# A score block computed as two halves of 256 columns instead of one of 512

## The chip, the cores and the metric

The kernel runs on one NeuronCore of one Trainium2 chip. The metric is device time in microseconds of one execution; a kernel is run several times and the median counts. Before the change the median of three runs is 823.33 us (822.6 to 824.64).

## The reference

One layer of graph attention over 4096 nodes of 256 features, with a mean ("global") term and an own ("e") term in the softmax, then a residual and a layer norm:

```python
lK = x @ Wlk;  lV = x @ Wlv + blv;  lQ = masked_x @ Wlq
local_scores = where(adj_matrix, lQ @ lK.T * scale, -1e9)        # 4096 x 4096
max_score = max(max(local_scores, axis=1), global_scores, es)
le, ge, ee = exp(local_scores - max_score), exp(global_scores - max_score), exp(es - max_score)
denom = sum(le) + ge + ee
res = le / denom @ lV + ge / denom * gV + ee / denom * eV
out = layernorm(x + maximum(res, masked_x))
```

All inputs are fp32 and the adjacency is one byte per entry. The work is dominated by two products per row tile: scores (128 rows x 256 x 4096 keys) and weights times values (128 rows x 4096 keys x 256).

## The kernel before

The rows are worked in 32 tiles of 128. The keys are cut into 8 blocks of 512. fp32 accuracy is kept by splitting each operand into a high and a low part, and by three matmuls for each product (high x high, high x low, low x high). `three_passes` (lines 431 to 435) issues them, so almost every matmul of the trace has line L433, L434 or L435, and they are told apart by their tiles. Each matmul has a weight load of its own (PEld in the profile).

*Preparation (first 68 us).* The query and key weights are multiplied into one matrix (`a_hi`, `a_lo`), so that the scores are the masked input times `kt`, where `kt_hi` and `kt_lo` hold the transformed keys (128 partitions, 2 chunks of features, 4096 keys). `keys` computes them with matmuls of 512 columns (tiles `ps<-xs_hi,a_hi` and so on), and `values` computes `val` with matmuls of 256 columns in groups of six (`ps<-wv_hi,xs_hi`). `val` holds the high and the low part of the values beside each other.

*Main part.* TensorE's program is a row of slots, eight for each tile; slot j issues

- `scores(i, par, j)`: six matmuls of 512 columns into one of four score banks of PSUM. Stationary are the two feature chunks of the turned masked input, `mt_hi` and `mt_lo` (one pair of buffers for even and one for odd tiles, `par`), moving are 512 keys of `kt_hi` and `kt_lo`. Before the first matmul stands a wait until VectorE has emptied that bank (`s_masked`, four blocks back), and the last one signals `s_ready`.
- `weigh_values`, for the block six slots back: twelve matmuls of 256 columns (four key chunks, three passes) with the exponentiated and transposed scores `pt_hi`, `pt_lo` stationary and `val` moving. They wait for `pt_ready`, which VectorE signals.
- in slot 6 also `self_values`: six matmuls of 258 columns with `mt_hi`, `mt_lo` stationary and `we_hi`, `we_lo` moving.

The order is written out by hand, the same for all engines: VectorE (`mask_scores`, L823) adds the mask to a score block and takes the row maximum, ScalarE (L653) computes the exponentials, VectorE turns squares of 32x32 (L853), the DMA queue of SyncE carries them through memory and back so that the tile is transposed, ScalarE and VectorE split them into `pt_hi` (L664) and `pt_lo` (L860). In the last tile TensorE does the transposes itself (L553). GpSimd builds the mask (L373). The inner pairs of tiles run in a hardware loop.

Of the kernel before, what the change touches and what calls it, by code (L numbers as in the profile page):

```python
# [14 lines left out]
D = 256  # L15
C = D // P
TILES = N // P
PAIRS = TILES // 2
KEYS = 512
# [18 lines left out]
S_BANK, T_BANK, O_BANK, M_BANK, E_BANK = 0, 0, 4, 6, 6  # L38
S_BANKS = 4
# [12 lines left out]
def at_least(engine, semaphore, value):  # L52

    if not isinstance(value, int) or value > 0:
        engine.wait_ge(semaphore, value)
# [21 lines left out]
def gnn_resnorm(nc, x, adj, masked_x, wlq, wlk, wlv, blv, wgq, wgk, wgv, bgv, wes, wev, bev, out):  # L77
# [15 lines left out]
    with ExitStack() as ctx:  # L93
        def sb(name, shape, dt, where=ctx):
            return where.enter_context(nc.sbuf_tensor(name, shape, dt))
# [5 lines left out]
        kt_hi = sb("kt_hi", [P, C, N], F32R)  # L101
        kt_lo = sb("kt_lo", [P, C, N], F32R)
# [15 lines left out]
        mt_hi = [sb(f"mt_hi{k}", [P, C, P], F32R) for k in range(2)]  # L118
        mt_lo = [sb(f"mt_lo{k}", [P, C, P], F32R) for k in range(2)]
# [37 lines left out]
        ps = ctx.enter_context(nc.psum_tensor("ps", [P, 8, KEYS], F32))  # L157
# [272 lines left out]
        def _(pe):  # L430
            def three_passes(o, w_hi, w_lo, m_hi, m_lo, start, stop):

                pe.matmul(o, w_hi, m_hi, start=start, stop=False, skip_group_check=True)  # L433
                pe.matmul(o, w_hi, m_lo, start=False, stop=False, skip_group_check=True)  # L434
                return pe.matmul(o, w_lo, m_hi, start=False, stop=stop, skip_group_check=True)  # L435
# [50 lines left out]
            for r in range(C):  # L486
                for cc in range(C):
                    last = pe.matmul(ps[:, 7, r * D:(r + 1) * D], wk_t[:, cc, r * P:(r + 1) * P],
                                     wq_t[:, cc, :], start=(cc == 0), stop=(cc == C - 1))
# [42 lines left out]
            def scores(i, par, j):  # L532
                s = 2 * BLOCKS * i + BLOCKS * par + j
                if j == 0:
                    pe.wait_ge(mt_split, 2 * i + par + 1)
                if isinstance(i, int) and i == 0 and par == 0:
                    pe.wait_ge(k_split, j + 1)
                at_least(pe, s_masked, s + 1 - S_BANKS)
                for cc in range(C):
                    block_keys = slice(j * KEYS, (j + 1) * KEYS)  # L540
                    last = three_passes(ps[:, S_BANK + j % S_BANKS, :], mt_hi[par][:, cc, :],
                                        mt_lo[par][:, cc, :], kt_hi[:, cc, block_keys],
                                        kt_lo[:, cc, block_keys], cc == 0, cc == C - 1)
                last.then_inc(s_ready, 1)

            def transpose_weights(i, par, g):
# [35 lines left out]
            def slot(i, par, j):  # L582
                if exists(i):
                    scores(i, par, j)
                ti, tpar, g = behind(i, par, j, SPLIT_LAG)
                if exists(ti) and is_last(ti, tpar):
                    transpose_weights(ti, tpar, g)
                vi, vpar, g = behind(i, par, j, VALUE_LAG)
                if exists(vi):
                    weigh_values(vi, vpar, g)  # L590
                if isinstance(i, int) and i == 0 and par == 0:
                    global_key(j)
                if j == 6 and exists(i):
                    self_values(i, par)
# [394 lines left out]
```

## Time and profile before

| | |
|---|---|
| median of three runs | 823.33 us |
| the profiled execution | 824.39 us, of which 822.6 us are the span from the first to the last instruction |
| TensorE matmuls | busy 803.1 us (98%), 5224 |
| TensorE weight loads | 727.7 us (88%), 5224 |
| VectorE | 657.5 us (80%) |
| ScalarE | 338.8 us (41%) |
| GpSimd | 253.7 us (31%) |
| mean granted clock of TensorE | 0.994 |
| DMA | 170.32 MB, mean 207 GB/s |

The profile is one execution. Matmuls overlap: a matmul of 512 columns has a duration of about 0.39 us, and the next one starts after about 0.23 us. So the busy share of TensorE says that it never rests, but not how fast it goes; the cadence is read from the starts in the timeline.

### The profile page before, as it was taken

The page shows a single profiled execution, that of the slowest core. Times are in us where ns is not written, and L with a number is a line of the kernel's source. Part 1 is how long each engine was busy: PE and PEld are TensorE (multiplying, and loading weights), DVE is VectorE, ACT ScalarE, POOL GpSimd, SP SyncE. Part 2 cuts the span into 40 slices and gives each one's busy share as a digit, 9 for nine tenths or more (in the row PEclk, how much of TensorE's full clock was granted, in tenths as well). Part 3 has the DMA queues.
Part 4 walks back from the last instruction along what each step waited for, and adds up shares of the span by engine and source line. Part 5 has one row for each costly group of instructions (what it writes and reads, how often), then busy time and mean ns, then how long its engine had stood idle before and what let it go on. Part 6 is the DMA issues. An engine that isn't in the chain of part 4 may idle for free.

```text
span 822.6 us, 16982 instructions
## 1 busy us (share of the span) xinstructions
PE 803.1 (98%) x5224; PEld 727.7 (88%) x5224; DVE 657.5 (80%) x1373; ACT 338.8 (41%) x593; POOL 253.7 (31%) x295
## 2 busy tenths in 40 slices
PE   6999899999999999999999999999999999999996
PEld 5898799999999999899999999999999999999986
DVE  3777678889888888888888888888898888888864
ACT  1441344444444334444444433444444343444451
POOL 0003143323233333333223333333323333333220
PEclk9999999999999999999999999999999999999999
DMA  7211787677878787787878788786778788887731
GB/s 223 77 51 39 212 259 226 217 219 229 226 216 236 230 252 237 214 240 210 232 208 234 225 248 249 228 234 216 222 217 224 215 236 249 240 235 220 219 84 33
DMA packets 152965, 170.32 MB, mean 207 GB/s; under 512 B 46832, under 2 KB 128880, under 8 KB 152944
## 3 DMA queue, kind: packets, MB, share of 16 engines
q1 hardware_dynamic: 152944, 170.06, 71.3%
q8 instruction: 11, 0.18, 0.1%
q14 instruction: 10, 0.08, 0.0%
HBM read 100.80 MB, written 69.21 MB: 207 GB/s over the span
## 4 chain that ended last, share of the span: by engine, by line
PE 94%; DVE 2%; DMA 2%; SPq 1%; ACT 1%; issue 1%; POOL 0%; POOLq 0%; DVEq 0%; ACTq 0%
PE ps L433 31%; PE ps L435 31%; PE ps L434 31%; DMA x_in<-in_x_dram 1%; PE ps L457 1%; SPq L262 0%; PE ps L553 0%; DMA score<-spare 0%; DMA spare<-turned 0%; DVE kt_lo L761 0%; DVE pt_lo L860 0%; ACT score L653 0%; ACT pt_hi L664 0%; DVE turned L853 0%; SPq L299 0%
## 5 line engine op out<-in xcount | busy, mean ns | idle before, releaser
L373 POOL TENSOR_SCALAR score<-adj_in 128x1024 f32<-128x1024 uint8 x128 | 135.6, 1060 | 517.0 <-DVE pt_lo L860 408.9
L664 ACT ACTIVATE pt_hi<-score 128x512 fp32r<-128x512 f32 x248 | 156.3, 631 | 327.7 <-PE ps L435 319.2
L433 PE MATMUL ps<-val,pt_hi 128*128 128x256 f32 x1024 | 286.3, 280 | 4.1 <-DVE pt_lo L860 4.1
L435 PE MATMUL ps<-val,pt_lo 128*128 128x256 f32 x1024 | 284.7, 278 | 0.0
L434 PE MATMUL ps<-val,pt_hi 128*128 128x256 f32 x1024 | 284.1, 277 | 0.0
L823 DVE CUSTOM_DVE_ANT_0 score<-ps,score 128x512 f32<-128x512 f32 x256 | 173.7, 679 | 89.6 <-PE ps L435 87.3
L433 PEld LDWEIGHTS ps<-val,pt_hi 128*128 128x128 f32 x1024 | 192.5, 188 | 16.4 <-DVE pt_lo L860 5.3
L433 PE MATMUL ps<-kt_hi,mt_hi 128*128 128x512 f32 x512 | 203.0, 396 | 0.0
L435 PE MATMUL ps<-kt_hi,mt_lo 128*128 128x512 f32 x512 | 202.6, 396 | 0.0
L434 PEld LDWEIGHTS ps<-val,pt_hi 128*128 128x128 f32 x1024 | 193.2, 189 | 10.5
L434 PE MATMUL ps<-kt_lo,mt_hi 128*128 128x512 f32 x512 | 201.8, 394 | 0.0
L435 PEld LDWEIGHTS ps<-val,pt_lo 128*128 128x128 f32 x1024 | 192.5, 188 | 0.0
L860 DVE TENSOR_TENSOR pt_lo<-score,pt_hi 128x512 fp32r<-128x512 f32 x248 | 183.9, 742 | 6.6 <-ACT pt_hi L664 6.4
L853 DVE STREAM_TRANSPOSE turned<-score 128x1024 f32<-128x1024 f32 x124 | 153.8, 1241 | 21.4 <-ACT score L653 21.4
L653 ACT ACTIVATE score<-score,small 128x1024 f32<-128x1024 f32 x128 | 145.6, 1138 | 0.0
L435 PEld LDWEIGHTS ps<-kt_hi,mt_lo 128*128 128x128 f32 x512 | 96.3, 188 | 22.8
L434 PEld LDWEIGHTS ps<-kt_lo,mt_hi 128*128 128x128 f32 x512 | 97.0, 189 | 11.8
L433 PEld LDWEIGHTS ps<-kt_hi,mt_hi 128*128 128x128 f32 x512 | 96.4, 188 | 11.9
L650 ACT ACTIVATE parts<-tops,small 128x2 f32<-128x2 f32 x32 | 9.5, 296 | 94.8 <-DVE small L831 94.8
L384 POOL TENSOR_SCALAR by_bev<-bev_all,parts 128x256 f32<-128x256 f32 x32 | 40.1, 1254 | 0.0
L382 POOL TENSOR_SCALAR by_gv<-gv,parts 128x256 f32<-128x256 f32 x32 | 29.9, 934 | 15.2 <-DVE own L845 7.4
L389 POOL TENSOR_TENSOR by_gv<-by_gv,by_bev 128x256 f32<-128x256 f32 x32 | 23.6, 738 | 4.4
(88 smaller groups left out, 587.7 us busy)
## 6 DMA issues: line engine op xcount, KB each, us to landing
spare<-turned SPq DMA_DIRECT2D x124, 512.0 KB, 3.8
score<-spare SPq DMA_DIRECT2D x496, 128.0 KB, 3.9
adj_in<-in_adj_dram SPq DMA_DIRECT2D x64, 256.0 KB, 4.4
x_in<-in_x_dram SPq DMA_DIRECT2D x8, 512.0 KB, 3.8
m_in<-in_L_gnn_masked_x_dram SPq DMA_DIRECT2D x64, 64.0 KB, 3.3
fin_in<-in_L_gnn_masked_x_dram SPq DMA_DIRECT2D x32, 128.0 KB, 3.5
fin_in<-in_x_dram SPq DMA_DIRECT2D x32, 128.0 KB, 4.5
out_dram<-y SPq DMA_DIRECT2D x32, 128.0 KB, 3.4
```

What stands on the lines that cost most here:

```text
L373: gp.tensor_scalar(score[par][:, cols], adj_in[:, cols], -1.0, MASKED, ALU.add, ALU.mult).then_inc(bias_ready, 1)
L382: gp.tensor_scalar(by_gv[:], gv[:], parts[par][:, PIECES:PIECES + 1], None, ALU.mult).then_inc(gv_scaled, 1)
L384: gp.tensor_scalar(by_bev[:], bev_all[:], parts[par][:, PIECES + 1:PIECES + 2], None, ALU.mult).then_inc(bev_scaled, 1)
L389: gp.tensor_tensor(by_gv[:], by_gv[:], by_bev[:], ALU.add).then_inc(shared_ready, 1)
L433: pe.matmul(o, w_hi, m_hi, start=start, stop=False, skip_group_check=True)
L434: pe.matmul(o, w_hi, m_lo, start=False, stop=False, skip_group_check=True)
L435: return pe.matmul(o, w_lo, m_hi, start=False, stop=stop, skip_group_check=True)
L653: act.activation(score[par][:, cols], score[par][:, cols], ACT.Exp, bias=neg_max[par][:], accum_out=parts[par][:, piece:piece + 1]).then_i ...
L664: act.activation(by_squares(pt_hi[g % 2][:]), transposed(par, g, is_last(i, par)), ACT.Copy).then_inc(pt_hi_ready, 1)
L823: dve.tensor_tensor_reduce(mine, ps[:, S_BANK + j % S_BANKS, :], mine, 1.0, LOWEST, ALU.add, ALU.max, tops[par][:, 2 + j:3 + j]).then_inc( ...
L853: dve.transpose(turned[:, piece].rearrange("p b (k q) -> p k b q", q=B), score[par][:, piece_keys(piece)].rearrange("p (k b q) -> p k b q" ...
L860: dve.tensor_tensor(by_squares(pt_lo[g % 2][:]), transposed(par, g, is_last(i, par)), by_squares(pt_hi[g % 2][:].bitcast(F32)), ALU.subtra ...
```

## The change

`scores` computes the same 128 x 512 block as two halves. For each half of 256 keys it issues the six matmuls (two feature chunks, three passes) into the half's columns of the same PSUM bank. Waits and signal stay at the block's beginning and end. `D` is 256, so `KEYS // D` is 2.

```diff
                 at_least(pe, s_masked, s + 1 - S_BANKS)
-                for cc in range(C):
-                    block_keys = slice(j * KEYS, (j + 1) * KEYS)
-                    last = three_passes(ps[:, S_BANK + j % S_BANKS, :], mt_hi[par][:, cc, :],
-                                        mt_lo[par][:, cc, :], kt_hi[:, cc, block_keys],
-                                        kt_lo[:, cc, block_keys], cc == 0, cc == C - 1)
+                for h in range(KEYS // D):
+                    some_keys = slice(j * KEYS + h * D, j * KEYS + (h + 1) * D)
+                    for cc in range(C):
+                        last = three_passes(ps[:, S_BANK + j % S_BANKS, h * D:(h + 1) * D],
+                                            mt_hi[par][:, cc, :], mt_lo[par][:, cc, :],
+                                            kt_hi[:, cc, some_keys], kt_lo[:, cc, some_keys], cc == 0,
+                                            cc == C - 1)
                 last.then_inc(s_ready, 1)
```

On TensorE, one score block inside the loop stood like this between two value blocks (`ps` is PSUM; after the arrow the moving and then the stationary tile):

```order
L435 MATMUL ps<-val,pt_lo 128x256
L433 MATMUL ps<-kt_hi,mt_hi 128x512 [waits s_masked]
L434 MATMUL ps<-kt_lo,mt_hi 128x512
L435 MATMUL ps<-kt_hi,mt_lo 128x512
L433 MATMUL ps<-kt_hi,mt_hi 128x512
L434 MATMUL ps<-kt_lo,mt_hi 128x512
L435 MATMUL ps<-kt_hi,mt_lo 128x512
L433 MATMUL ps<-val,pt_hi 128x256 [waits pt_ready]
```

Now the first half of the same block on TensorE; the second half follows with six more such rows and no wait, and then the value block with its wait as before:

```order
L435 MATMUL ps<-val,pt_lo 128x256
L433 MATMUL ps<-kt_hi,mt_hi 128x256 [waits s_masked]
L434 MATMUL ps<-kt_lo,mt_hi 128x256
L435 MATMUL ps<-kt_hi,mt_lo 128x256
L433 MATMUL ps<-kt_hi,mt_hi 128x256
L434 MATMUL ps<-kt_lo,mt_hi 128x256
L435 MATMUL ps<-kt_hi,mt_lo 128x256
L433 MATMUL ps<-kt_hi,mt_hi 128x256
```

Six rows of 512 columns became twelve of 256; nothing changed its place against the value blocks, and the other engines' rows are the same.

## Rows read from the trace of the kernel before

**Rows 1.** The page: busy us, share of the span and instructions of each engine.
```profile
PE 803.1 (98%) x5224; PEld 727.7 (88%) x5224; DVE 657.5 (80%) x1373; ACT 338.8 (41%) x593; POOL 253.7 (31%) x295
```

**Rows 2.** The page: chain that ended last, shares by engine.
```profile
PE 94%; DVE 2%; DMA 2%; SPq 1%; ACT 1%; issue 1%; POOL 0%; POOLq 0%; DVEq 0%; ACTq 0%
```

**Rows 3.** Waits: who waited for whom, us in total, times, longest.
```profile
DVE score L823 <- PE ps L435: 87.3, 139, 1.6
...
PEld ps L433 <- DVE pt_lo L860: 5.3, 5, 3.2
...
PE ps L433 <- DVE pt_lo L860: 4.1, 2, 2.8
```

**Rows 4.** Windows: length, busy us (instructions) by engine, clock, DMA share, GB/s.
```profile
core 0: us, PE busy (x) PEld busy (x) DVE busy (x) ACT busy (x) POOL busy (x), PEclk, DMA share, GB/s
...
90.60:787.80 697.20, 694.42 (x4531) 629.51 (x4531) 581.13 (x1254) 294.31 (x513) 236.72 (x268) 1.00 0.80 230
```

**Rows 5.** Timeline of TensorE, one slot: start us, duration us, line, tiles.
```profile
405.78 0.39 PE L433 MATMUL ps<-kt_hi,mt_hi 128*128 128x512 f32 x1
...
407.18 0.28 PE L433 MATMUL ps<-val,pt_hi 128*128 128x256 f32 x1
407.30 0.28 PE L434 MATMUL ps<-val,pt_hi 128*128 128x256 f32 x1
...
408.43 0.28 PE L435 MATMUL ps<-val,pt_lo 128*128 128x256 f32 x1
408.55 0.39 PE L433 MATMUL ps<-kt_hi,mt_hi 128*128 128x512 f32 x1
```

**Rows 6.** Timeline of TensorE, the six 258-column matmuls of one tile.
```profile
419.61 0.28 PE L433 MATMUL ps<-we_hi,mt_hi 128*128 128x258 f32 x1
...
420.33 0.39 PE L433 MATMUL ps<-kt_hi,mt_hi 128*128 128x512 f32 x1
```

**Rows 7.** Timeline of TensorE in the preparation, 512 and then 256 columns.
```profile
61.02 0.39 PE L433 MATMUL ps<-xs_hi,a_hi 128*128 128x512 f32 x1
...
62.38 0.28 PE L433 MATMUL ps<-wv_hi,xs_hi 128*128 128x256 f32 x1
...
62.73 0.28 PE L433 MATMUL ps<-wv_hi,xs_hi 128*128 128x256 f32 x1
...
63.57 0.28 PE L434 MATMUL ps<-wv_lo,xs_hi 128*128 128x256 f32 x1
```

**Rows 8.** Line 434: duration ns least/median/most, first and last start.
```profile
L434 PE MATMUL ps<-val,pt_hi x1024: 276/276/415, 95.9 to 815.2; 128*128 128x256 f32 x171
...
L434 PE MATMUL ps<-kt_lo,mt_hi x512: 387/393/632, 68.2 to 788.3; 128*128 128x512 f32 x171
...
L434 PE MATMUL ps<-wv_lo,xs_hi x64: 281/283/415, 16.7 to 65.0; 128*128 128x256 f32 x64
...
L434 PE MATMUL ps<-we_lo,mt_hi x64: 280/283/419, 81.0 to 787.1; 128*128 128x258 f32 x64
```

**Rows 9.** Four transposes in the last tile: timeline, and group (busy us, mean ns).
```profile
799.18 0.60 PE L553 MATMUL ps<-ident,score 128*128 128x128 f32 x4
...
L553 PE MATMUL ps<-ident,score 128*128 128x128 f32 x32 | 4.8, 272 | 0.0
```

**Rows 10.** Timeline of TensorE, a slot at another time.
```profile
222.42 0.40 PE L433 MATMUL ps<-kt_hi,mt_hi 128*128 128x512 f32 x1
...
223.80 0.28 PE L433 MATMUL ps<-val,pt_hi 128*128 128x256 f32 x1
...
225.22 0.40 PE L433 MATMUL ps<-kt_hi,mt_hi 128*128 128x512 f32 x1
```

**Rows 11.** Timeline of TensorE, first 258-column matmul of three tiles.
```profile
144.79 0.28 PE L433 MATMUL ps<-we_hi,mt_hi 128*128 128x258 f32 x1
...
442.47 0.28 PE L433 MATMUL ps<-we_hi,mt_hi 128*128 128x258 f32 x1
...
786.61 0.28 PE L433 MATMUL ps<-we_hi,mt_hi 128*128 128x258 f32 x1
```

## The prediction

> **What bounds the kernel now.** I read the engine totals first, and the reader is to see there that TensorE is busy 98% of the span, with as many weight loads as matmuls [rows 1]. The chain of work that ended last says the same: 94% of it is TensorE [rows 2]. Then the list of waits: TensorE waits 4.1 us in all for VectorE's low halves of the weights, its weight loads 5.3 us, while VectorE waits 87.3 us for TensorE's score blocks [rows 3]. So nothing feeds TensorE late; what counts is how far apart the starts of its matmuls lie. The windows show one long stretch from 90.6 to 787.8 us where TensorE is busy 694.42 of 697.20 us at the full clock and VectorE 581.13 us [rows 4]. The granted clock there is 1.00, the 2.4 GHz level. Of the 256 blocks that the change touches all but the first and last few lie in this stretch.
>
> A matmul's duration says little, since the next one starts before it ends. I therefore took starts from the timeline of TensorE. In one slot of a tile, a score block (six matmuls of 512 columns) begins at 405.78, the value block (twelve of 256 columns) at 407.18 and the next score block at 408.55 [rows 5]: 1.40 us for the scores and 1.37 us for the values. Both blocks stream 3072 columns, so they are nearly the same work in two shapes. Inside the value block the starts lie (408.43 - 407.30) / 10 = 0.113 us apart [rows 5]; the score matmuls lie 1.40 / 6 = 0.233 us apart.
>
> **The change part by part.** *Removed:* per score block, six weight loads with six matmuls of 512 columns. *Added:* twelve weight loads with twelve matmuls of 256 columns. There are 32 tiles x 8 blocks = 256 score blocks, so 1536 more loads and 1536 more matmuls, and the columns streamed stay the same. *Kept:* the waits ahead of a block stand before the first half alone, and the one signal to VectorE still follows the last matmul, so the masking cannot start earlier. No DMA, no queue and no instruction of another engine moves.
>
> The whole sum is therefore the length of the new score block against 1.40 us. The trace of before has 256-column matmuls in three places, and they do not agree:
>
> - The value block: 0.113 us each. Twelve would take 1.36 to 1.37 us.
> - The six matmuls per tile for the masked input's own values, which have the same stationary tiles (the high and low part of the turned masked input) as the scores, the same group of six, and 258 columns. They start at 419.61, and what follows starts at 420.33 [rows 6]: 0.72 / 6 = 0.120 us each. Two columns are worth 2 x 0.113 / 256 = 0.001 us, so 0.119 us for 256 columns, and twelve take 1.43 us.
> - The values of the preparation, exactly 256 columns wide in groups of six: from 62.73 to 63.57 are seven starts, 0.120 us each [rows 7]. Twelve take 1.44 us.
>
> What sets the two levels apart can be read a little further. In the preparation, the 512-column matmuls with other stationary tiles start (62.38 - 61.02) / 6 = 0.227 us apart [rows 7], which is twice 0.113. So at their best a matmul costs the same per column in both widths. Score matmuls at 0.233 us and the slow 256-column ones at 0.120 us each stand 0.006 to 0.007 us above that, one amount per matmul and not per column. The list of durations agrees: a median of 276 ns for the value matmuls, 283 for both slow families, 393 for the scores against a least of 387 [rows 8]. My reading is that with some pairs of operands a matmul that streams beside the next weight load loses about 0.006 us, once per load. Score operands pay this now six times a block. With twelve loads they would pay it twelve times: 12 x 0.1135 + 12 x 0.006 = 1.434 us, between the two slow rows. That is an inference; the direct rows for it are the 1.43 and 1.44 us above.
>
> I take 1.435 us, 0.035 us more than now: 256 x 0.035 = +9.0 us. I choose the slow rows over the value block because the 258-column row shares the score's stationary tiles and its grouping, and the 512-column rows of the scores already show the surcharge, which those of the value block do not. The bounds of this term are 256 x (1.36 - 1.40) = -10.2 us and 256 x (1.44 - 1.40) = +10.2 us.
>
> Is there room for the added loads at all? Four 128-column transposes with a load each take 0.60 us together, the last of them 0.272 us [rows 9]: the starts are (0.60 - 0.272) / 3 = 0.109 us apart, though they stream half as many columns. So a load needs at most 0.109 us, and beside a 256-column stream of 0.113 us it is hidden with 0.004 us to spare. Beside a 512-column stream the spare time is over 0.1 us. The cover is thin: a delay of 0.01 us in a load is hidden now and would show afterwards. The Trainium skill ("TensorE: Matmul & The Clock Gate", section LDWEIGHTS) puts a weight load at its columns over 1.2 GHz, which makes 107 ns here, an estimate that is as long as the 107 ns of 256 columns at 2.4 GHz. By that rule alone the added loads stay just hidden and cost nothing; the rows at 0.120 us speak against relying on it.
>
> *The value block behind it.* It is not edited, but its cadence has two levels as well. At 222.42 a slot reads 1.38 us of scores and then 1.42 us of values (223.80 to 225.22) [rows 10], against 1.37 us in the slot above. How rare that is: from 144.79 to 786.61 are 28 tiles [rows 11], 641.82 us; a tile without it takes 442.47 - 419.61 = 22.86 us [rows 6, 11], and 28 of those are 640.08 us. The 1.74 us left over are some 50 slots at 0.03 to 0.04 us, of about 250. The level holds over neighbouring blocks, so what a score block leaves behind seems to choose it. I take no change: +0. The bounds are -1.7 us (none slow any more) and 0.05 x 200 = +10 us (all slow).
>
> *VectorE, ScalarE, the DMAs:* at nothing. VectorE is idle 116 us in the stretch [rows 4]; a slot longer by 0.035 us only adds idle time. If the slot became shorter by 0.04 us, 10 us over the kernel, the 87.3 us of waiting for scores [rows 3] would cover it.
>
> **The sum.** The profiled execution took 824.39 us (span 822.6 and 1.79 around it). 824.39 + 9.0 = 833.4 us for such an execution. The median of the runs before, 823.33, lies 1.06 us lower, so the forecast is 832.3 us, slower by 1.1%. Its own range is 830 to 835 us: 1.43 and 1.44 us give 831.0 and 833.6, and the value block's level may move by a tenth of its bounds either way.
>
> **The rivals.**
>
> *Faster: the score halves run like the value block.* Twelve matmuls in a row may fall into the 0.113 us rhythm, as the value block does after its first matmul. For it: same widths, same count of twelve, same place between the same neighbours. Against it: the score matmuls do not reach the 0.227 us that would go with it, and the 258-column row does not reach 0.113 although it comes straight after a value block. Price: 256 x -0.03 = -7.7 us, up to -9.4 with the value blocks all at their fast level: 814 to 816 us, 815 in the middle. It decides from a block of less than 1.39 us.
>
> *Slower still: the slow level spreads to the value blocks.* Score blocks at 1.43 and value blocks at 1.42 us: 7.7 + 10 = +17.7 us, 841 us. For it: the two neighbouring slots of one level show that the level is carried over a score block. Against it: after the 512-column blocks, whose own surcharge is the same, the values fell back to 0.113 us in four slots of five.
>
> *No change: half a 512-column matmul costs half.* 12 x 0.233 / 2 = 1.40 us, 823.3 us. That would mean that the surcharge goes by columns. Against it: 0.120 us is more than half of 0.233.
>
> *A fixed cost per matmul and no surcharge per load.* The rows bound it: 2 x 0.113 against 0.227 us leaves 0 to 0.002 us per added matmul, so up to 1536 x 0.002 = +3 us, 826.4 us. Beside this stands a rule of the Trainium skill ("TensorE: Matmul & The Clock Gate", section Back-to-back issue gap): columns over 2.4 GHz and 2.5 ns for each matmul. By its figure the sum would be 1536 x 2.5 ns = +3.8 us, an estimate, 827.2 us. The trace doesn't bear out the absolute values (233 and 113 ns here; the rule gives 216 and 109).
>
> **How the numbers follow.** The forecast case 0.52, slower still 0.13, no change 0.08, fixed cost 0.05, faster 0.22. About 0.3% (2.5 us) is what a measurement of this kernel can tell from no change. Slower by more: 0.52 + 0.13 + 0.05 = 0.70; within: 0.08; faster: 0.22. The range leaves out the lower half of the faster case (0.10) and the upper part of the slower one (0.07): 815 to 842 us. It is wide because the signs differ; the forecast's own is 830 to 835.
>
> **What would show it.** In the profile after, the 3072 score matmuls should have a median duration near 283 ns and starts 0.119 to 0.120 us apart, and a score block 1.43 to 1.44 us from its first start to the value block's. At 276 ns and 0.113 us the faster rival holds. The value block should still read 1.37 us in most slots; 1.42 everywhere is the slower rival. TensorE's waits should stay under 10 us, VectorE's wait for scores should grow by about as much as the span, and the clock in the long stretch should stay at 1.00. The prediction is wrong if the score block stays below 1.42 us, or if the difference lies outside the slots.

## The result and the profile after

The changed kernel takes 825.99 us in the median (824.53 to 827.74, 22 runs) against 824.05 us before (822.47 to 825.57, 22 runs): ratio 1.0027, 95% interval 1.002 to 1.0034. It is slower by 1.9 us, which is clear of noise but inside the 0.3% that I had called no change. I had forecast 832.3 us.

Page of the changed kernel, its busy row (us, share of the span, instructions) and its chain by engine:

```profile
PE 804.4 (97%) x6760; PEld 797.4 (97%) x6760; DVE 658.8 (80%) x1373; ACT 339.0 (41%) x593; POOL 252.9 (31%) x295
...
PE 92%; DMA 2%; DVE 2%; SPq 1%; ACT 1%; issue 1%; POOL 0%; POOLq 0%; DVEq 0%; ACTq 0%
```

There are 1536 matmuls and loads more, as intended; loads are now busy as long as matmuls, 97% against 88% [rows 1]. The other engines did not move.

Timeline of TensorE in the changed kernel (start us, duration us, line, tiles): one slot, then the first 258-column matmul of two tiles that lie 28 tiles apart.

```profile
402.27 0.28 PE L433 MATMUL ps<-kt_hi,mt_hi 128*128 128x256 f32 x1
...
403.68 0.28 PE L433 MATMUL ps<-val,pt_hi 128*128 128x256 f32 x1
...
405.05 0.28 PE L433 MATMUL ps<-kt_hi,mt_hi 128*128 128x256 f32 x1
...
145.97 0.28 PE L433 MATMUL ps<-we_hi,mt_hi 128*128 128x258 f32 x1
...
789.41 0.28 PE L433 MATMUL ps<-we_hi,mt_hi 128*128 128x258 f32 x1
```

The score block takes 403.68 - 402.27 = 1.41 us where it took 1.40 [rows 5], the value block 1.37 us. With three decimals, which the starts in the trace have, the usual blocks read: scores 1.397 before and 1.415 after, values 1.369 before and 1.365 after. A tile now takes (789.41 - 145.97) / 28 = 22.98 us against (786.61 - 144.79) / 28 = 22.92 [rows 11], 1.6 us over these 28 tiles. From the first score matmul to the end of the span the two traces differ by 1.2 us, 755.8 against 754.6. The spans, 825.2 and 822.6 us, differ by more, since the preparation of this one execution is 1.5 us longer: the first score matmul starts at 69.5 instead of 68.0 us. That start varies from one execution to the next, from 66.0 (e10) to 69.5 us in the traces of this case.

| term, from the starts in the two traces | before | after | worth |
|---|---|---|---|
| usual score block | 1.397 | 1.415 | 256 x 0.018 = +4.6 us |
| usual value block | 1.369 | 1.365 | 248 x -0.004 = -1.0 us |
| value blocks at the slow level, 1.42 us | 50 of 248 | 0 of 248 | 50 x -0.048 = -2.4 us |

Blocks of 1.45 us and more, those of the last tile and a few beside stops at the start, stand in both traces and are not counted as slow. The 50 slow blocks of before are not scattered. Eight of them fill the slots ahead of the third tile's 258-column group. The other 42 are seven stretches of six: each begins in slot 1 of a tile, always the second tile of a loop pass (the loop's body is two tiles), and lasts up to that tile's 258-column group, through the whole score blocks in between. Timeline of TensorE before, the end of one such stretch:

```profile
235.03 0.28 PE L433 MATMUL ps<-val,pt_hi 128*128 128x256 f32 x1
...
236.45 0.28 PE L433 MATMUL ps<-we_hi,mt_hi 128*128 128x258 f32 x1
...
237.18 0.41 PE L433 MATMUL ps<-kt_hi,mt_hi 128*128 128x512 f32 x1
...
238.58 0.28 PE L433 MATMUL ps<-val,pt_hi 128*128 128x256 f32 x1
...
239.95 0.39 PE L433 MATMUL ps<-kt_hi,mt_hi 128*128 128x512 f32 x1
```

The value block takes 1.42 us ahead of the group and 1.37 behind it.

Durations on line 434 in the changed kernel (ns, least/median/most, first and last start):

```profile
L434 PEld LDWEIGHTS ps<-kt_lo,mt_hi x1024: 186/188/194, 69.5 to 791.2; 128*128 128x128 f32 x171
L434 PE MATMUL ps<-kt_lo,mt_hi x1024: 278/282/288, 69.6 to 791.3; 128*128 128x256 f32 x171
L434 PEld LDWEIGHTS ps<-val,pt_hi x1024: 187/188/193, 97.6 to 817.8; 128*128 128x128 f32 x171
L434 PE MATMUL ps<-val,pt_hi x1024: 275/277/286, 97.7 to 817.9; 128*128 128x256 f32 x171
```

The halved score matmuls of this line have a median of 282 ns, near the 283 of the slow families [rows 8] and above the 277 of the values. But the least is 278: within one block the twelve starts lie 113, 120, 112, 117, 123, 120, 120, 115, 117, 122, 120 and 116 ns apart, 118 on average, where I had taken 119.5.

### The profile page after: what moved, and what is told of

Read it like the earlier page. It is cut to its first block, busy times and chain, and to the rows that moved or that the text cites. A ratio compares the mean times of both kernels' runs of the same rounds, so it can differ in the third digit from the quotient of the medians.

```text
span 825.2 us, 20054 instructions
## 1 busy us (share of the span) xinstructions
PE 804.4 (97%) x6760; PEld 797.4 (97%) x6760; DVE 658.8 (80%) x1373; ACT 339.0 (41%) x593; POOL 252.9 (31%) x295
## 4 chain that ended last, share of the span: by engine, by line
PE 92%; DMA 2%; DVE 2%; SPq 1%; ACT 1%; issue 1%; POOL 0%; POOLq 0%; DVEq 0%; ACTq 0%
PE ps L433 31%; PE ps L434 30%; PE ps L435 30%; DMA x_in<-in_x_dram 1%; DMA spare<-turned 1%; DMA adj_in<-in_adj_dram 1%; PE ps L457 1%; SPq L299 0%; PE ps L555 0%; SPq L262 0%; DVE kt_lo L763 0%; ACT score L655 0%; DVE pt_lo L862 0%; DVE turned L855 0%; DVE xs_lo L742 0%
## 5 line engine op out<-in xcount | busy, mean ns | idle before, releaser
L434 PE MATMUL ps<-kt_lo,mt_hi 128*128 128x256 f32 x1024 | 289.2, 282 | 0.0
L433 PE MATMUL ps<-kt_hi,mt_hi 128*128 128x256 f32 x1024 | 288.4, 282 | 0.0
L435 PE MATMUL ps<-kt_hi,mt_lo 128*128 128x256 f32 x1024 | 286.4, 280 | 0.0
L825 DVE CUSTOM_DVE_ANT_0 score<-ps,score 128x512 f32<-128x512 f32 x256 | 173.7, 679 | 90.1 <-PE ps L435 86.7
L433 PEld LDWEIGHTS ps<-kt_hi,mt_hi 128*128 128x128 f32 x1024 | 193.0, 189 | 0.1
L435 PEld LDWEIGHTS ps<-kt_hi,mt_lo 128*128 128x128 f32 x1024 | 192.7, 188 | 0.0
L434 PEld LDWEIGHTS ps<-kt_lo,mt_hi 128*128 128x128 f32 x1024 | 192.4, 188 | 0.1
```

Of the source, the lines that this page charges most:

```text
L825: dve.tensor_tensor_reduce(mine, ps[:, S_BANK + j % S_BANKS, :], mine, 1.0, LOWEST, ALU.add, ALU.max, tops[par][:, 2 + j:3 + j]).then_inc( ...
```

## The experiments

Two theories stood against each other at first. P: what a matmul loses beside the next weight load depends on where the two tiles start in a row of SBUF, counted in steps of 128 bytes. G: it depends on how the matmuls are grouped and on the two moving tiles they alternate between. In the kernel before, `kt_hi`, `kt_lo`, `val`, `mt_hi` and `mt_lo` start at a multiple of 128 bytes and `pt_hi`, `pt_lo` 64 bytes past one (added up from the tile sizes in the kernel, each rounded up to 32 bytes). So scores have equal offsets and values different ones. That is also true in the changed kernel.

**e1 and e2: the scores' stationary tiles 64 bytes lower.** `small` is exactly 64 bytes.

```diff
-        small = sb("small", [P, 16], F32)
         adj_in = sb("adj_in", [P, N], U8)
         m_in = sb("m_in", [P, C, 2, P], F32)
         mt_hi = [sb(f"mt_hi{k}", [P, C, P], F32R) for k in range(2)]
         mt_lo = [sb(f"mt_lo{k}", [P, C, P], F32R) for k in range(2)]
+        small = sb("small", [P, 16], F32)
```

e1, the kernel before with this edit:

> The kernel before, with one 64-byte tile (small) laid out behind the four stationary tiles of the scores instead of ahead of them, so that mt_hi and mt_lo start 64 bytes lower (at 64 instead of 0 in steps of 128 bytes, where pt_hi and pt_lo already stand). Nothing else moves. Theory P (place: a stationary and a moving tile that start at the same offset in steps of 128 bytes disturb each other, which costs the score matmuls about 6 ns for each weight load): the score block falls from 1.397 to about 1.36 us, six starts 0.227 us apart, the six 258-column matmuls from 0.716 to about 0.68 us; 256 x 0.037 = 9.5 us and 1 us less, near 813 us. Theory G (grouping: the loss comes from going back and forth between two moving tiles 32 KB apart, kt_hi and kt_lo, where the values have both parts in one row; addresses in steps of 128 bytes do not matter): no change, score block 1.39 to 1.40 us, time within 2 us.

Measured: 820.99 us against 824.01, ratio 0.9965 (0.995 to 0.9981). The whole score block stayed at 1.395 us and the value block read 1.365 us, with one of 248 at the slow level. The 258-column group went from 0.717 to 0.708 us, where P had 0.68. So theory P missed on the 512-column blocks and mostly on the group, and most of the 3 us came from the value blocks, whose tiles had not moved.

e2, the changed kernel with it:

> The changed kernel with the same shift of mt_hi and mt_lo by 64 bytes. Theory P: the score block of twelve falls from 1.415 to about 1.36 us (0.1135 us a matmul), near 812 us, and halves then cost the same as whole blocks. Theory G: score block stays at 1.41 to 1.42 us, time 826 us.

Measured: 835.84 us, ratio 1.0142 (1.0117 to 1.0167) to the kernel before. Neither theory had said this. The timeline of TensorE shows what happened:

```profile
117.25 0.28 PE L433 MATMUL ps<-kt_hi,mt_hi 128*128 128x256 f32 x1
...
118.61 0.28 PE L433 MATMUL ps<-val,pt_hi 128*128 128x256 f32 x1
...
119.97 0.28 PE L433 MATMUL ps<-we_hi,mt_hi 128*128 128x258 f32 x1
...
120.68 0.28 PE L433 MATMUL ps<-kt_hi,mt_hi 128*128 128x256 f32 x1
...
122.09 0.28 PE L433 MATMUL ps<-val,pt_hi 128*128 128x256 f32 x1
...
123.51 0.28 PE L433 MATMUL ps<-kt_hi,mt_hi 128*128 128x256 f32 x1
```

This is the third 258-column group; the first (79.4 us) is followed by stops of TensorE, and the second (96.5 us) ran at half the clock, its matmuls 214 ns apart. Ahead of it scores and values take 1.36 us each, what P had forecast. Behind it they take 1.41 and 1.42 us, and so they did in every slot up to the last tile. The unedited value block went with it. The level is thus not a property of one matmul but of the running sequence, and it lasts.

**e3: the values' stationary tiles at the scores' offset.**

```diff
-        tops = [sb(f"tops{k}", [P, 2 + BLOCKS], F32) for k in range(2)]
+        tops = [sb("tops0", [P, 2 + BLOCKS], F32)]
...
         pt_lo = [sb(f"pt_lo{k}", [P, KEYS], F32R) for k in range(2)]
+        tops.append(sb("tops1", [P, 2 + BLOCKS], F32))
```

> The changed kernel with tops1 laid out behind pt_lo, so that the stationary tiles of the value block, pt_hi and pt_lo, start at 0 instead of 64 in steps of 128 bytes, as the scores' do. Theory P: the value block rises from 1.365 to 1.41 to 1.44 us, +11 to +18 us over 248 blocks. Theory G: the value block stays at 1.365 us.

Measured: 843.14 us, 17 us more than the changed kernel. Timeline of TensorE in e3:

```profile
400.41 0.28 PE L434 MATMUL ps<-val,pt_hi 128*128 128x256 f32 x1
...
401.84 0.28 PE L434 MATMUL ps<-kt_hi,mt_hi 128*128 128x256 f32 x1
...
403.26 0.28 PE L434 MATMUL ps<-val,pt_hi 128*128 128x256 f32 x1
```

The value block takes 1.43 us, the last seven of its starts 120 ns apart, like the preparation's [rows 7], whose tiles also have equal offsets. The score block, whose tiles stayed where they were, rose as well, from 1.415 to 1.42 us. Theory P holds here for the values, G does not. This is one execution, 15 us above the highest of the 22 of the changed kernel.

**e4: quarters instead of halves.**

```diff
-                for h in range(KEYS // D):
+                for h in range(KEYS // P):
```

and 128 columns for 256 in the slices.

> The changed kernel with each score block computed in four quarters of 128 columns, 24 weight loads and 24 matmuls. This takes the cover of the loads away: if a load needs 0.109 us by itself, as four transposes in the last tile suggest, the score block takes 24 x 0.109 = 2.6 us or more (with the surcharge of 0.005 to 0.011 us a load up to 2.88 us), and the time rises by 256 x 1.2 to 1.46 us = 307 to 375 us. If loads were faster than that and only the stream counted, 24 x 0.057 = 1.37 us and no rise.

Measured: 1175.38 us. Timeline of TensorE in e4:

```profile
402.18 0.22 PE L433 MATMUL ps<-kt_hi,mt_hi 128*128 128x128 f32 x1
...
404.81 0.33 PE L433 MATMUL ps<-val,pt_hi 128*128 128x256 f32 x1
```

A block takes 2.63 us, 24 x 0.110. That a pair of load and matmul does not come closer than this fits the 0.109 us read from four transposes [rows 9]; halves, at 0.113 to 0.118 us, stay just above it. Whether it is the load itself or something else that each such pair pays, no run here separates. By the Trainium skill ("TensorE: Matmul & The Clock Gate", section LDWEIGHTS) a load takes its columns over 1.2 GHz, an estimate of 107 ns for 128 columns; the trace agrees within 3 ns.

The rise of 351 us against the kernel before is within the 307 to 375 expected, but not all of it is the score blocks: 256 x 1.23 = 315 us. The value blocks took 1.426 us instead of 1.369, 248 x 0.057 = 14 us, and the remaining 22 us fit a stretch at the lower clock: from its first score matmul to the second 258-column group e4 takes 72.1 us against 29.7 before, 23 us more than 16 blocks x 1.23 us explain. Windows of e4 (columns as in [rows 4]):

```profile
85.00:137.00 52.00, 52.00 (x246) 52.00 (x246) 13.89 (x30) 5.97 (x11) 3.62 (x4) 0.50 0.30 91
```

The granted clock was 0.50 there, the 1.2 GHz level, though TensorE was busy throughout and had been since the first score matmul; from 145 us on it was 1.00, and the 0.110 us are read there.

**e5 and e9: one whole block behind the 258-column group.** Layout as in e2.

```diff
-                for h in range(KEYS // D):
-                    some_keys = slice(j * KEYS + h * D, j * KEYS + (h + 1) * D)
+                width = KEYS if j == BLOCKS - 1 else D
+                for h in range(KEYS // width):
+                    some_keys = slice(j * KEYS + h * width, j * KEYS + (h + 1) * width)
```

Theory R was formed from e2: matmuls and loads of one width fall into a rhythm that lasts, fast or slow, and something can throw it from one to the other.

> The changed kernel with mt_hi and mt_lo 64 bytes lower (as e2), and with the score block of slot 7, the one right behind the six 258-column matmuls, as six matmuls of 512 columns again. In e2 score and value blocks ran at 1.360 us each until the first 258-column group, and at 1.413 us ever after. Theory R (rhythm: loads and matmuls of one width fall into a rhythm that lasts; the 258-column group throws it to the slow one, and a row of 512-column matmuls gives it time to fall back): the seven halved blocks and their value blocks read 1.36 us each, the whole one 1.40 and the value block behind it 1.37; a tile of 7 x 2.72 + 2.77 + 0.71 = 22.52 us against 22.92 before, near 811 us. Theory O (the slow level of e2 is that of the shifted operands and the first microseconds were the exception): halved blocks at 1.41 us in most slots, 830 us or more.

Measured: 814.0 us against 823.07, ratio 0.9903 (0.9869 to 0.9938). Timeline of TensorE in e5, one 258-column group and what follows:

```profile
414.80 0.28 PE L433 MATMUL ps<-we_hi,mt_hi 128*128 128x258 f32 x1
...
415.51 0.40 PE L433 MATMUL ps<-kt_hi,mt_hi 128*128 128x512 f32 x1
...
416.91 0.28 PE L433 MATMUL ps<-val,pt_hi 128*128 128x256 f32 x1
...
418.28 0.28 PE L433 MATMUL ps<-kt_hi,mt_hi 128*128 128x256 f32 x1
...
419.64 0.28 PE L433 MATMUL ps<-val,pt_hi 128*128 128x256 f32 x1
...
421.00 0.28 PE L433 MATMUL ps<-kt_hi,mt_hi 128*128 128x256 f32 x1
```

The whole block takes 1.40 us, the value block behind it 1.37, and from then on each block takes 1.36 us. Of the 224 halved blocks 204 and of the 248 value blocks 191 take 1.36 us. The same kernel once more:

> The kernel of e5 once more, in more rounds: its 1.360 us blocks should be there again in nearly every tile. Theory R: 812 to 816 us, ratio 0.985 to 0.993; if the rhythm is set by chance in each execution, single runs reach 819 us or more.

Measured: 815.38 us, ratio 0.9907 (0.9891 to 0.9924). In this trace 24 value blocks were at the slow level (over 1.405 us), in e5's 7. This kernel is faster than the kernel before by 1%, and than the changed one by a little more. All but one of the slow blocks of both traces again form stretches, one in e5 and four in e9, each from slot 1 of a loop pass's second tile up to the next group.

**e6 and e7: the 258-column group's rows at multiples of 128 bytes.** Layout otherwise as in e2; the lines that move the identity out and add 64 bytes of padding, so that the other tiles keep their offsets, are left out here.

```diff
-        we_hi = sb("we_hi", [P, C, D + 2], F32R)
-        we_lo = sb("we_lo", [P, C, D + 2], F32R)
+        we_hi = sb("we_hi", [P, C, D + 32], F32R)[:, :, 0:D + 2]
+        we_lo = sb("we_lo", [P, C, D + 32], F32R)[:, :, 0:D + 2]
```

e6 has all blocks halved:

> The changed kernel with mt_hi and mt_lo 64 bytes lower and with the rows of we_hi and we_lo padded from 258 to 288 columns, so that all four start at a multiple of 128 bytes; they stood at 0, 8, 32 and 40 bytes past one. (The identity's 512 bytes, which make room for it, are laid in the preparation's space and built again for the last tile; that adds under 1 us there.) All blocks halved. Theory R with the cause of the kick in the crooked starts: the 258-column group falls from 0.708 to about 0.69 us and no longer throws the rhythm; all blocks at 1.36 us, a tile 8 x 2.72 + 0.69 = 22.45 us, near 808 us. Theory R with the cause in the two extra columns: the kick stays, 1.413 us for all blocks, 835 us as e2. Theory O: as the latter.

Measured: 813.74 us; its single runs were 811.53, 813.46, 814.03 and 834.19 us, and the ratio of the first three is 0.9884 (0.9864 to 0.9904). The fourth took as long as e2, but no trace of it was kept, so what it did is not shown. The group did not become shorter, 0.717 us in the median against 0.713 in e2. In the timeline of TensorE in e6 the sequence recovers behind it without a whole block:

```profile
412.85 0.28 PE L441 MATMUL ps<-we_hi,mt_hi 128*128 128x258 f32 x1
...
413.56 0.28 PE L441 MATMUL ps<-kt_hi,mt_hi 128*128 128x256 f32 x1
...
414.95 0.28 PE L441 MATMUL ps<-val,pt_hi 128*128 128x256 f32 x1
...
416.31 0.28 PE L441 MATMUL ps<-kt_hi,mt_hi 128*128 128x256 f32 x1
...
417.67 0.28 PE L441 MATMUL ps<-val,pt_hi 128*128 128x256 f32 x1
```

The first score block takes 1.39 us, then 1.36 each. In two of the tiles a stop of about 150 ns in slot 1 was followed by 1.41 us up to the next group, which ended it. e7 has whole blocks in the same layout:

> The kernel before (whole blocks of 512) with the same layout as e6. Every theory: score blocks near 1.395 us and value blocks near 1.365 us as in e1, 819 to 821 us; if padding alone brought the gain, it would show here too. The loss of the 512-column matmuls against 0.227 us did not go with the shift of 64 bytes in e1 and should not here.

Measured: 831.02 us, ratio 1.0094 (1.0077 to 1.0111), a miss of every theory. Timeline of TensorE in e7:

```profile
401.88 0.28 PE L441 MATMUL ps<-val,pt_hi 128*128 128x256 f32 x1
...
403.29 0.39 PE L441 MATMUL ps<-kt_hi,mt_hi 128*128 128x512 f32 x1
...
404.68 0.28 PE L441 MATMUL ps<-val,pt_hi 128*128 128x256 f32 x1
```

Scores take 1.39 us and values 1.41 in nearly all slots: here the whole blocks carry the slow rhythm on instead of ending it. So "a whole block lets it fall back" is at most true of e5's layout, not in general; the slow stretches of before went on through whole blocks too.

**e8: the changed kernel, only slot 7's block whole** (the edit of e5 without the shift).

> The changed kernel with its own layout and only slot 7's score block whole again. Theory R: with mt_hi and mt_lo at 0 in steps of 128 bytes the halved blocks keep their 1.415 us whatever stands before them, the whole one takes 1.40; a gain of 32 x 0.02 us, under 1 us, near 825 us.

Measured: 824.98 us in one execution. Timeline of TensorE in e8:

```profile
406.28 0.28 PE L433 MATMUL ps<-kt_hi,mt_hi 128*128 128x256 f32 x1
...
407.69 0.28 PE L433 MATMUL ps<-val,pt_hi 128*128 128x256 f32 x1
```

Halved blocks usually take 1.415 us and value blocks 1.365 us, as expected. e8 and e5 differ in nothing but the 64 bytes of `mt_hi` and `mt_lo`: the same instructions take 1.415 us a halved block with equal starts and 1.36 with starts 64 bytes apart. This pair is what shows that the halved scores of the case lose their time to where the tiles lie.

**e11 and e12: the offsets from the other side.** e11 is the kernel before with e3's edit:

> The kernel before with tops1 laid out behind pt_lo, so that pt_hi and pt_lo start at 0 in steps of 128 bytes (as e3, with whole score blocks). Theory P for the values: their block rises from 1.369 us to the 1.43 us of e3 here too, 248 x 0.06 = +15 us, near 838 us. If the level of e3 came from the halved blocks beside it: value blocks stay near 1.37 us, 824 us.

Measured: 835.1 us in one execution, value blocks 1.43 us, though whole score blocks stand between them. e12 moves the other operand:

```diff
+        small = sb("small", [P, 16], F32)
         kt_hi = sb("kt_hi", [P, C, N], F32R)
```

> The changed kernel with small laid out ahead of kt_hi, which shifts kt_hi, kt_lo and val up by 64 bytes and leaves mt_hi, mt_lo, pt_hi and pt_lo where they were. Theory P (what counts is whether stationary and moving tile start at the same offset in steps of 128 bytes): the scores now have different offsets, the values equal ones: value blocks at 1.43 us as in e3, score blocks able to reach 1.36 us or the 1.413 of e2, near 840 us. Theory A (what counts is where the stationary tile stands, whatever the moving one's place): score blocks stay at 1.415 and value blocks at 1.365 us, 826 us.

Measured: 842.86 us in one execution. Timeline of TensorE in e12:

```profile
401.70 0.28 PE L433 MATMUL ps<-kt_hi,mt_hi 128*128 128x256 f32 x1
...
403.12 0.28 PE L433 MATMUL ps<-val,pt_hi 128*128 128x256 f32 x1
...
404.56 0.28 PE L433 MATMUL ps<-we_hi,mt_hi 128*128 128x258 f32 x1
```

The value block takes 1.44 us although its stationary tiles stayed where they were: of its tiles only `val` moved, to their offset. For the values that is theory P, against theory A. The scores, whose offsets now differ, read 1.42 us here in the even 118 ns of e2's slow rhythm, no less than with equal ones: different starts allow the 1.36 us but do not bring them by themselves.

**e10 and e14: both kernels of the case a second time.**

> The kernel before, unchanged, for a second trace: how far the slow level of its value blocks (1.417 us, 50 of 248 in the first trace) depends on the execution. If it is a matter of the layout alone: 50 again. If chance moments start it: another number, and the time differs by 0.05 us for each block; 824 us at 50, 822 us at none.

Measured: 820.73 us and 18 value blocks over 1.405 us, where the first trace had 50. They are three stretches of six, placed as in the first trace. How many there are is therefore a matter of the execution; where they can begin is not.

> The changed kernel, unchanged, for a second trace. If the value blocks' level is set by the blocks ahead of them: again hardly any at 1.417 us, score blocks at 1.415, 825 to 827 us. If their slow level comes by chance in an execution: some tens at 1.417 us here.

Measured: 825.61 us, none again, score blocks 1.415 us and value blocks 1.365.

**e13: what in the 258-column group throws the rhythm.** e2's kernel, but from the third tile on it leaves out the group's last two columns, the own and the global score, so that its output is no longer that of the reference; one execution.

```diff
+                n = D + 2 if isinstance(i, int) and i == 0 else D
...
-                    last = three_passes(ps[:, E_BANK + par, 0:D + 2], mt_hi[par][:, cc, :],
-                                        mt_lo[par][:, cc, :], we_hi[:, cc, :], we_lo[:, cc, :],
+                    last = three_passes(ps[:, E_BANK + par, 0:n], mt_hi[par][:, cc, :],
+                                        mt_lo[par][:, cc, :], we_hi[:, cc, 0:n], we_lo[:, cc, 0:n],
```

> The kernel of e2 (all blocks halved, mt_hi and mt_lo 64 bytes lower), with the 258-column group cut to 256 columns from the third tile on; the two scalar columns it leaves out (own and global score) keep the values of the first two tiles. The rows of we_hi and we_lo stand as crooked as before (0, 8, 32 and 40 bytes past a multiple of 128). If the two extra columns throw the rhythm: the group is harmless now and blocks stay at 1.36 us, 810 to 813 us. If the crooked starts do: 1.413 us as in e2, 834 us. If the fast rhythm never starts because the first two tiles still have 258 columns and nothing lets it fall back: also 834 us, and then the trace tells only whether a later group changes the level.

Measured: 815.95 us against 820.92. Timeline of TensorE in e13:

```profile
121.75 0.28 PE L433 MATMUL ps<-we_hi,mt_hi 128*128 128x256 f32 x1
...
122.46 0.29 PE L433 MATMUL ps<-kt_hi,mt_hi 128*128 128x256 f32 x1
...
123.86 0.28 PE L433 MATMUL ps<-val,pt_hi 128*128 128x256 f32 x1
...
125.22 0.28 PE L433 MATMUL ps<-kt_hi,mt_hi 128*128 128x256 f32 x1
```

Behind the narrower group one score block takes 1.40 us, then they are at 1.36 again, and stay there up to the next group in all tiles but five. In those five the first matmul of a value block was followed only after 149 to 160 ns, and the sequence went on at 1.41 us; the next group ended it. Other stops of this kind left the fast rhythm as it was. The narrower group's own matmuls still lie 118 to 119 ns apart on average (0.71 us for six), as with all columns in e2, and in e6 they did with rows that start straight; so neither the columns nor the rows' starts account for these few ns. But with the two extra columns gone the fast rhythm comes back every time. In e6 it came back with the columns kept and the rows moved. Each of the two edits was enough in its one trace, and neither cause stands alone.

## Why the prediction was wrong

- *What bounds the kernel:* right. The waits of the changed kernel (us in total, times, longest) are those of before [rows 3], and the difference lies in the slots. One sign missed: VectorE's wait for scores was to grow with the span, and went from 87.3 to 86.7 us.

```profile
DVE score L825 <- PE ps L435: 86.7, 140, 1.6
...
PEld ps L433 <- DVE pt_lo L862: 5.8, 6, 2.8
...
PE ps L433 <- DVE pt_lo L862: 4.5, 3, 2.6
```

- *The score block at 1.435 us: mis-sized, this is the main step that failed.* It measured 1.415 us, +0.018 instead of +0.035 us and +4.6 instead of +9.0 us. I had priced it from the 258-column group, since that shares the stationary tiles, and from the preparation's values. e5 shows that sharing the stationary tile is not what counts: with the same stationary tiles, 64 bytes lower, the halves reach 1.36 us, and without the shift (e8) they stay at 1.415. The loss follows the offset between stationary and moving tile and the sequence that runs. The preparation's values do have the scores' equal offsets, yet run at 120 ns where the halved scores run at 118; why the scores, which alternate between two moving tiles, lose less was not tried.
- *"One amount per matmul, once per load":* not confirmed. The 512-column blocks kept their 0.233 us in e1, where e5's halves in the same layout reach 0.113. Twelve halves can thus cost less than six wholes, 1.36 against 1.395 us, which no fixed surcharge per load gives. The 0.227 us that the surcharge was measured from are also only part of a group: they are the last six of twelve. The first six of that group in the preparation, which stand behind 256-column matmuls as a score block does, take (61.02 - 59.63) / 6 = 0.231 us each, nearly the scores' 0.233:

```profile
59.63 0.40 PE L433 MATMUL ps<-xs_hi,a_hi 128*128 128x512 f32 x1
...
61.02 0.39 PE L433 MATMUL ps<-xs_hi,a_hi 128*128 128x512 f32 x1
```

- *The value block, taken at no change with a bound of -1.7 us: wrong.* It gave back 3.4 us between the two profiled executions: 1.0 us since the usual block is 4 ns shorter, and 2.4 us since the slow level was gone. The bound was too small: the tile time covers 28 tiles and so only 42 of the 50 slow blocks, in a slow slot the whole score block is some 8 ns shorter, which hides part of each, and the 4 ns of the usual block were not foreseen. e14 shows none again and e10 shows 18 instead of 50 before, so that of the 3.4 us some 0.048 x 18 + 1.0 = 1.9 us would remain with the second trace of before. That the level holds over neighbouring blocks was seen rightly. That what a score block leaves behind chooses it is not shown: in the traces of before every slow stretch but the first begins at one place of a loop pass and ends at the 258-column group, with the same whole score blocks throughout. Why none began in the changed kernel, in two traces, was not tried.
- *The weight load's cover:* it held in the halves; e4 gives 0.110 us as the least that a load and its matmul took together.
- *The rivals:* the fast one (0.1135 us a matmul) is real, but needed the 64 bytes: e5, e6. The slower one, value blocks at 1.42 us, is real too, in e2. That of no change, at 0.08, had the time nearly right for a wrong reason: the halves did cost more, 4.6 us, and 1.9 to 3.4 us of that were given back by blocks that the change does not touch.

The sum with the measured sizes is 4.6 - 1.0 - 2.4 = +1.2 us for the two profiles, and 4.6 - 1.9 = +2.7 with the second trace of before. From the first score matmul to the end the traces read +1.2 (754.6 and 755.8 us) and, e10 against e14, +2.8 (753.0 and 755.8); the 1.9 us of the medians lie between.

## What to carry to other kernels

When matmuls of 256 fp32r columns each load their own weights, stream and load are nearly as long as each other (113 and 109 ns here), and a few ns more or less set the cadence: read the starts, not the durations, and read them in several slots and in a second trace. Before splitting or merging such matmuls, compare where the stationary and the moving tile start modulo 128 bytes; moving a 64-byte tile changed the kernel before by -3 us (e1) and the changed one by +10 us (e2), and with one whole block per tile the shifted kernel was 9 us under the kernel before (e5), each more than the change under study. For scores and values the runs compare only starts that are equal and starts 64 bytes apart. A price from another group of matmuls of the same width is no price if its tiles lie elsewhere.

## What the runs showed of the hardware

- Two lasting cadences of the same 256-column sequence, at the full clock: 113.3 ns a matmul (1.36 us for twelve) and 117.7 (1.413). e2 held the slow one from 121 us up to its last tile. It began there at a 258-column group; in e6, e13 and the traces of before it ended at one.
- With stationary and moving tile at the same offset modulo 128 bytes, 256-column value matmuls run at 119 to 120 ns on average (value blocks of 1.43 and 1.44 us in e3, e11, e12), with 64 bytes between them at 113 to 118. Equal starts at 0 (e3) and at 64 (e12) read alike.
- A sequence of six 512-column score matmuls stayed at 0.232 to 0.233 us each with either offset (1.397 us before, 1.395 in e1). The preparation reaches 0.227 [rows 7] in the last six of twelve, with equal offsets. Why the scores do not was not found; the first twelve of the kernel, from 68.00 us without a value block between, also average 0.233.
- Matmuls of 128 fp32r columns, each with a weight load of 128, start 110 ns apart (e4), though they stream half the columns of the 113 ns ones.
- In e4 the granted clock was 0.50 from 85 to 137 us with TensorE busy all the time.
